# Vision tower with slice attention and expert layer: the final norm spread over VectorE, ScalarE and GpSimd

## The diff under test

The normalising passes move from VectorE to ScalarE, as scale times x plus shift, with a new small product shift = -mean x rstd on VectorE. The weights on GpSimd and the bias on VectorE become one instruction of 512 elements each, in place of two of 256. VectorE's steps are put in a new order over pairs p to p+3, and GpSimd's power runs two pairs ahead of its weights, in place of one.

```diff
 # GpSimd
             def last_weight(p, b):
                 pool.wait_ge(fin_normed, START + p + 1)
-                for i in range(2):
-                    two = x1e[:, b, 2 * i:2 * i + 2, 0:DIM]
-                    last = nc.gpsimd.tensor_tensor(two, two, wnorm[:, :, :], ALU.mult)
-                last.then_inc(fin_weighted, 1)
+                four = x1e[:, b, :, 0:DIM].rearrange("p (i t) d -> p i t d", i=2)
+                nc.gpsimd.tensor_tensor(four, four, wnorm[:, :, :].unsqueeze(1).to_broadcast([TT, 2, 2, DIM]),
+                                        ALU.mult).then_inc(fin_weighted, 1)
             inv_std(0, 0, fin_var_eps, fin_normed, fin_rstd)
+            inv_std(1, 1, fin_var_eps, fin_normed, fin_rstd)
             with pool.Fori(0, NPAIR // 2 - 1) as r:
                 for b in (0, 1):
-                    inv_std(2 * r + b + 1, 1 - b, fin_var_eps, fin_normed, fin_rstd)
+                    inv_std(2 * r + b + 2, b, fin_var_eps, fin_normed, fin_rstd)
                     last_weight(2 * r + b, b)
-            inv_std(NPAIR - 1, 1, fin_var_eps, fin_normed, fin_rstd)
             last_weight(NPAIR - 2, 0)
             last_weight(NPAIR - 1, 1)

 # VectorE
-            def last_norm(p, b):
-
-                dve.wait_ge(fin_done, START + p - 1)
-                norm_out(p, b, x1e[:, b], fin_rstd, fin_normed)
+            def last_stats(p, b):
+                for t in range(4):
+                    last = nc.vector.bn_stats(bnst[:, b, t, :], H[:, ds(p * 4 + t, 1), :]...)
+                last.then_inc(fin_stats, 1)
+
+            def last_meanvar(p, b):
+                dve.wait_ge(fin_stats, START + p + 1)
+                dve.wait_ge(fin_shift, START + p - 1)
+                nc.vector.memset(spare3[:, b:b + 1], 0.0)
+                for t in range(4):
+                    last = nc.vector.bn_aggr(mv[:, b, t, :], bnst[:, b, t, :])
+                last.then_inc(fin_meanvar, 1)
+
+            def last_eps(p, b):
+                dve.wait_ge(fin_meanvar, START + p + 1)
+                dve.wait_ge(fin_rstd, START + p - 1)
+                nc.vector.tensor_scalar(ve[:, b, :], mv[:, b, :, 1], EPS, None, ALU.add).then_inc(fin_var_eps, 1)
+
+            def last_shift(p, b):
+                dve.wait_ge(fin_rstd, START + p + 1)
+                dve.wait_ge(fin_normed, START + p - 1)
+                nc.vector.scalar_tensor_tensor(out=fshift[:, b, :], in0=mv[:, b, :, 0], scalar=-1.0, in1=rstd[:, b, :],
+                                               op0=ALU.mult, op1=ALU.mult).then_inc(fin_shift, 1)
 
             def last_bias(p, b):
                 dve.wait_ge(fin_weighted, START + p + 1)
-                for i in range(2):
-                    last = nc.vector.tensor_tensor(H[:, ds(p * 4 + 2 * i, 2), :], x1e[:, b, 2 * i:2 * i + 2, 0:DIM],
-                                                   bnorm[:, :, :], ALU.add)
-                last.then_inc(fin_done, 1)
-
-            def fin_stats_of(p, b):
-                stats(p, p, b, fin_stats, fin_meanvar, fin_var_eps, fin_rstd, fin_normed)
-            fin_stats_of(0, 0)
-            fin_stats_of(1, 1)
-            last_norm(0, 0)
-            with dve.Fori(0, NPAIR // 2 - 1) as r:
+                nc.vector.tensor_tensor(H[:, ds(p * 4, 4), :]..., x1e[:, b, :, 0:DIM]...,
+                                        bnorm[:, :, :].unsqueeze(1).to_broadcast([TT, 2, 2, DIM]),
+                                        ALU.add).then_inc(fin_done, 1)
+
+            def last_step(p, b, A=True, B=True, C=True):
+                if A:
+                    last_stats(p + 3, 1 - b)
+                if B:
+                    last_eps(p + 2, b)
+                if C:
+                    last_shift(p + 1, 1 - b)
+                last_bias(p, b)
+                if A:
+                    last_meanvar(p + 3, 1 - b)
+            last_stats(0, 0)
+            last_stats(1, 1)
+            last_meanvar(0, 0)
+            last_meanvar(1, 1)
+            last_eps(0, 0)
+            last_stats(2, 0)
+            last_eps(1, 1)
+            last_shift(0, 0)
+            last_meanvar(2, 0)
+            with dve.Fori(0, NPAIR // 2 - 2) as r:
                 for b in (0, 1):
-                    p = 2 * r + b
-                    fin_stats_of(p + 2, b)
-                    last_norm(p + 1, 1 - b)
-                    last_bias(p, b)
-            last_norm(NPAIR - 1, 1)
-            last_bias(NPAIR - 2, 0)
-            last_bias(NPAIR - 1, 1)
+                    last_step(2 * r + b, b)
+            ...                       # the last four steps, with A, B, C left off in turn
             dve.wait_ge(fin_done, START + NPAIR)

 # ScalarE
+            act.wait_ge(tower_added, START + 1 + LAYERS * NPAIR)
+            act.wait_ge(w_pl, 1)
+
+            def last_norm(p, b):
+
+                act.wait_ge(fin_shift, START + p + 1)
+                act.wait_ge(fin_done, START + p - 1)
+                for t in range(4):
+                    last = nc.scalar.activation(x1e[:, b, t, 0:DIM], H[:, ds(p * 4 + t, 1), :]...,
+                                                ACT.Identity, bias=fshift[:, b, t:t + 1], scale=rstd[:, b, t:t + 1])
+                last.then_inc(fin_normed, 1)
+            with act.Fori(0, NPAIR // 2) as r:
+                for b in (0, 1):
+                    last_norm(2 * r + b, b)
             act.wait_ge(w_dv, 3)
-            act.wait_ge(tower_added, START + 1 + LAYERS * NPAIR)
```

More of the change, by code:

```diff
@@ L51, in vit_slice_moe @@
         ve = sb("ve", [TT, 2, 4])
+        spare3 = sb("spare3", [1, 2])
         rstd = sb("rstd", [TT, 2, 4])
+        fshift = sb("fshift", [TT, 2, 4])
         half = sb("half", [TT, 4])
@@ L242, in vit_slice_moe @@
         fin_rstd = counter("fin_rstd")
+        fin_shift = counter("fin_shift")
         fin_normed = counter("fin_normed")
@@ L853, in norm_out @@
                 normalise(dst, p, b).then_inc(s_z, 1)
-            def last_norm(p, b):
-                dve.wait_ge(fin_done, START + p - 1)
-                norm_out(p, b, x1e[:, b], fin_rstd, fin_normed)
+            def last_stats(p, b):
+                for t in range(4):
+                    last = nc.vector.bn_stats(bnst[:, b, t, :], H[:, ds(p * 4 + t, 1), :].rearrange("p a d -> p (a d)"))
+                last.then_inc(fin_stats, 1)
[6 more added lines that the diff above has]
+                last.then_inc(fin_meanvar, 1)
@@ L870, in _ @@
-            fin_stats_of(1, 1)
-            last_norm(0, 0)
-            with dve.Fori(0, NPAIR // 2 - 1) as r:
-                for b in (0, 1):
-                    p = 2 * r + b
-                    fin_stats_of(p + 2, b)
-                    last_norm(p + 1, 1 - b)
-                    last_bias(p, b)
-            last_norm(NPAIR - 1, 1)
-            last_bias(NPAIR - 2, 0)
-            last_bias(NPAIR - 1, 1)
+                nc.vector.tensor_tensor(H[:, ds(p * 4, 4), :].rearrange("p (i t) d -> p i t d", i=2),
+                                        x1e[:, b, :, 0:DIM].rearrange("p (i t) d -> p i t d", i=2),
+                                        bnorm[:, :, :].unsqueeze(1).to_broadcast([TT, 2, 2, DIM]),
+                                        ALU.add).then_inc(fin_done, 1)
@@ L881, in _ @@
+            last_stats(2, 0)
[3 more added lines that the diff above has]
+            with dve.Fori(0, NPAIR // 2 - 2) as r:
+                for b in (0, 1):
+                    last_step(2 * r + b, b)
+            last_step(NPAIR - 4, 0)
+            last_step(NPAIR - 3, 1, A=False)
+            last_step(NPAIR - 2, 0, A=False, B=False)
+            last_step(NPAIR - 1, 1, A=False, B=False, C=False)
             dve.wait_ge(fin_done, START + NPAIR)
@@ L1226, in _ @@
                 gelu(g0 + NPAIR - 1, 1)
+            act.wait_ge(tower_added, START + 1 + LAYERS * NPAIR)
[4 more added lines that the diff above has]
+                for t in range(4):
+                    last = nc.scalar.activation(x1e[:, b, t, 0:DIM], H[:, ds(p * 4 + t, 1), :].rearrange("p a d -> p (a d)"),
+                                                ACT.Identity, bias=fshift[:, b, t:t + 1], scale=rstd[:, b, t:t + 1])
[3 more added lines that the diff above has]
+                    last_norm(2 * r + b, b)
             act.wait_ge(w_dv, 3)
-            act.wait_ge(tower_added, START + 1 + LAYERS * NPAIR)
             def first_x(p):
```

## The program it belongs to

```python
def layernorm(x, w, b):
    mu = jnp.mean(x, axis=-1, keepdims=True)
    var = jnp.mean(jnp.square(x - mu), axis=-1, keepdims=True)
    return (x - mu) * jax.lax.rsqrt(var + EPS) * w + b

for i in range(DEPTH):
    ...                       # attention and MLP, each added to h
h = layernorm(h, norm_w, norm_b)
h = jnp.concatenate([cls_tok rows, h], axis=1)
h = h + _L0_attn_ref(_layernorm(h), ...)
h = h + _L0_ffn_ref(_layernorm(h), ...)
```

## The kernel as it stood

| What | Value |
|---|---|
| Time, median of 3 runs | 7222.25 us (7220.35 to 7223.32) |
| The profiled execution's own time | 7220.73 us |
| Its span in the profile | 7218.9 us |
| Busy over the span | PE 90%, DVE 78%, ACT 60%, POOL 35% |
| The final norm, first statistics to end of last bias | 5538.60 to 5747.03 us |
| Busy in 5541.5 to 5752.0 us (210.5 us) | DVE 195.23, POOL 171.66, ACT 0.00, PE 4.16 us |

### One profiled run, no edit

The page is one execution under the profiler, slowest core; times in us unless marked ns, Lnnn a source line. Parts: engine busy times, 40 slices in busy tenths (PEclk is TensorE's granted clock), DMA queues, the critical chain, the costliest instruction groups (busy, mean ns, idle before and its releaser), DMA issues.

```text
span 7218.9 us, 212147 instructions
## 1 busy us (share of the span) xinstructions
PE 6506.2 (90%) x62893; PEld 5257.3 (73%) x62894; DVE 5665.5 (78%) x18268; ACT 4304.1 (60%) x8643; POOL 2498.2 (35%) x2251
## 2 busy tenths in 40 slices
PE   8999999998999999899999989999995099998654
PEld 8977777776777777677777767777764078887633
DVE  1288888787888888788888778888877888887543
ACT  0067777666777776677777557777763045554300
POOL 0032222263222226322222542222245744444622
PEclk9999999999999999999999989999998599998555
DMA  6644444203444430344443024444400000000011
GB/s 217 217 127 130 129 130 129 80 0 108 128 131 128 131 100 0 89 131 128 130 129 116 2 68 130 128 130 128 131 6 13 0 0 0 0 0 0 7 52 50
DMA packets 565778, 623.12 MB, mean 86 GB/s; under 512 B 84150, under 2 KB 515814, under 8 KB 565670
## 3 DMA queue, kind: packets, MB, share of 16 engines
q1 hardware_dynamic: 565670, 621.82, 29.0%
HBM read 400.77 MB, written 220.66 MB: 86 GB/s over the span
## 4 chain that ended last, share of the span: by engine, by line
PE 81%; SPq 5%; issue 4%; DVE 4%; ACT 4%; POOL 1%; DMA 1%; DVEq 0%; ACTq 0%; POOLq 0%
PE ps L1390 13%; PE ps L1365 12%; PE ps L1405 12%; PE ps L1542 5%; PE ps L1314 5%; PE ps L1431 3%; PE ps L1551 3%; PE ps L1446 3%; PE ps L1337 3%; SPq L448 3%; PE ps L1330 2%; PE ps L1332 2%; ACT U L1216 2%; PE ps L1594 2%; PE ps L1689 2%
## 5 line engine op out<-in xcount | busy, mean ns | idle before, releaser
L1141 ACT ACTIVATE U<-ps 99x396 f32<-99x396 f32 x4096 | 1992.9, 500 | 746.6 <-PE ps L1390 695.6
L704 DVE TENSOR_REDUCE mx<-ps 99x2 f32<-99x394 f32 x4096 | 2206.4, 563 | 237.3 <-PE ps L1365 206.3
L482 POOL TENSOR_TENSOR rstd<-ve,half 99x4 f32<-99x4 f32 x704 | 721.5, 1025 | 3427.0 <-DVE ve L675 2771.3
L1365 PE MATMUL ps<-QK 96*99 96x198 f32 x8192 | 1576.2, 285 | 11.6 <-DMA QK<-parts_d 7.6
L1390 PE MATMUL ps<-QK 112*99 112x198 f32 x8192 | 1573.7, 284 | 7.7 <-ACT QK L1131 3.7
L1365 PEld LDWEIGHTS ps<-QK 96*99 96x99 f32 x8192 | 1059.5, 168 | 335.6 <-issue 210.8
L1390 PEld LDWEIGHTS ps<-QK 112*99 112x99 f32 x8192 | 1041.8, 166 | 296.6 <-issue 147.3
L1405 PE MATMUL ps<-U 99*32 99x198 f32 (+1 forms) x16384 | 953.8, 339 | 0.5
L1405 PEld LDWEIGHTS ps<-U 99*32 99x32 f32 (+1 forms) x16384 | 392.5, 109 | 215.1 <-ACT U L1141 2.0
L1551 PE MATMUL ps<-w,U 128*99 128x128 f32 x4096 | 489.5, 273 | 0.0
L1551 PEld LDWEIGHTS ps<-w,U 128*99 128x99 f32 x4096 | 457.1, 167 | 1.2 <-issue 0.7
(11 more groups left out here) (171 smaller groups left out, 11191.5 us busy)
## 6 DMA issues: line engine op xcount, KB each, us to landing
parts_d<-parts SPq DMA_DIRECT2D x256, 792.0 KB, 3.3
QK<-parts_d SPq DMA_DIRECT2D x1536, 99.0 KB, 2.2
QK<-parts_d SPq DMA_DIRECT2D x3072, 49.5 KB, 2.1
U<-in_patches SPq DMA_DIRECT2D x128, 588.0 KB, 3.7
GB<-gbe_d SPq DMA_DIRECT2D x64, 99.0 KB
out_h<-OB SPq DMA_DIRECT2D x64, 99.0 KB
out_h<-OB SPq DMA_DIRECT2D x64, 97.0 KB
out_h<-OB SPq DMA_DIRECT2D x128, 1.0 KB
```

The source lines that it names most:

```text
L482: nc.gpsimd.tensor_tensor(rstd[:, b, :], ve[:, b, :], half[:, :], ALU.pow).then_inc(s_pw, 1)
L704: nc.vector.reduce_max(mx[:, qt, 2 * t:2 * t + 2], bank(S_BANK + u % 2, TT, W2).rearrange("p (e m) -> p e m", e=2)[:, :, 0:VT], AX.X).then ...
L1141: nc.scalar.activation(PT[:, v, :], bank(T_BANK + v % 2, TT, W2), ACT.Exp, scale=SCALE).then_inc(probs_ready, 1)
L1365: last = nc.tensor.matmul(ps[0:TT, S_BANK + u % 2, e * NT:(e + 1) * NT], QK[0:96, b, t, 0, jj * NT + qt * TT:jj * NT + (qt + 1) * TT], QK[ ...
```

## Forecast, written ahead of the run

The prediction took a closed chain between VectorE and GpSimd in the final norm as the bound: 4.54 us a pair for 3.22, 61 steps at 1.32 us more giving 80.5, so about 80 us more, 7302 us, range 7284 to 7318.

## Measured

Change in run time: +0.96%.

| | Before | After |
|---|---|---|
| Time, median | 7221.99 us (7220.35 to 7223.32) | 7290.93 us (7289.85 to 7292.34) |
| Ratio | | 1.0096, 95% interval [1.0078, 1.0113] |
| Span of the profiled execution | 7218.9 us | 7289.0 us |
| Final norm, first statistics to end of last bias | 208.4 us | 278.5 us |
| The rest of the span | 7010.5 us | 7010.5 us |

The kernel became 69 us slower, and all of it lies in the final norm: outside of it the two spans agree to 0.1 us. The window row of the kernel after (busy us and instructions of each engine, TensorE's granted clock, DMA) shows that no engine is the limit there.

A forecast was written before the change was run, and what follows sets the result against it.

The forecast's parts named there:

- The closed chain: Final norm: bias, mean/variance, statistics, eps, power, weights, next bias follow one another with hardly any overlap, 4.54 us a pair.
- The size of a step: Final norm, one pair: bias 0.65, statistics and mean/variance 1.31, eps to power 0.25, power 1.01, weights 1.27, hand-over 0.05; 4.54 us.
- statistics with mean/variance: VectorE's part of the step in the final norm, put at 1.31 us from the kernel before.
- The weights: GpSimd's 99x512 add with a broadcast row, put at 1.27 us since VectorE is idle then.
- hand-overs: Hand-over and loop overhead in each step of the final norm, put at about 0.05 us.
- The ends: Final norm: first bias about 1.3 us later; last two pairs, without power and statistics, give back about 1.3.
- ScalarE off the path: Final norm: ScalarE's four passes at 0.39 us fit in the slack of a whole step.
- VectorE's work at about 2.4 us a pair: Final norm: taking the normalising passes off VectorE should leave it about 2.4 us a pair.
- The other side: Final norm: weights and power run beside VectorE's work, GpSimd alone limits at 2.5 us a pair, 7176 us; chance of faster 0.04.

## Looking back

### Why the prediction was right, and where its sum was off

The main cause of the 69 us is the new order of the steps, and in it one place: GpSimd multiplies pair p by the weights only after it has raised pair p+2 to the power, that power waits for an eps which VectorE issues in the same step just ahead of the bias of p, and the bias waits for the weights. So bias, mean/variance, statistics, eps, power and weights follow one another, 4.36 us a pair where it was 3.22. With GpSimd's two lines exchanged alone the kernel took 7187.1 us in place of 7290.9; with the old order and all of the new operations it took 7219.0 us, the same as before the change (7221.3 us beside it). With the new order kept and only the eps moved ahead of the statistics, so that those drop out of the chain, it took 7261.7 us, and 7251.2 with mean and variance in PSUM besides.

- **The closed chain, as forecast.** The prediction's mechanism was that one step becomes a single chain with hardly any overlap. The profile shows it: VectorE 122, ScalarE 105 and GpSimd 137 us busy of 275, and both partners waiting for each other at every pair. The prediction said 7302 us in a range of 7284 to 7318; it came to 7290.9.
- **The size of a step, 4.54 us forecast, 4.36 measured.** From start to start the step is bias 0.62 us, mean/variance and statistics 1.12, eps 0.31, power 0.97, weights 1.34. Most of the difference is one term: statistics with mean/variance were taken from the gap of the kernel before as 1.31 us, and take 1.12 (0.35 from mean/variance to statistics, 0.77 from there to the eps). In the new order each works on another pair, and the gap between them is gone: the statistics begin 0.08 us before mean/variance ends in one step and 0.03 us after it in the next, and the eps 0.08 us before the statistics end, where in the kernel before mean/variance began 0.05 us after the end of the statistics, and the eps 0.03 us after that of mean/variance. The weights were put at 1.27 us and are 1.17, but the bias starts some 0.17 us after they end, more than the 0.05 that the sum had, without a row, for hand-overs; these two cancel by luck. Over 61 steps the difference of 0.19 us in this term is about 11 us, nearly all of what the forecast was too high.
- **The ends.** The prediction let the first bias come 1.3 us later and the last two pairs give that back. It came 1.1 us later, and nothing was given back (0.4 us more): the bias of pair 61 lasted 1.65 us in place of 0.69, as the weights of 62 ran beside it until 5812.1, 0.55 us before it ended, and the bias of 63 waited for weights that had waited for ScalarE's passes.
- **ScalarE off the path, as forecast.** A pass was put at 0.39 us and lasts 0.48, but passes overlap, and four take 1.65 us in place of 1.56. It made no difference: with every pass done twice the kernel took 7293.2 us, 2 more.
- **VectorE's work at about 2.4 us a pair** was too much: 122 us over the 63 pairs of the window is 1.9. The sum did not use it.
- **The other side, GpSimd alone as the limit with 7176 us.** With the weights ahead of the power it came to 7187 us, 2.66 us a pair and not 2.5, since ScalarE's passes then stood in a loop over two pairs, from shift through passes, weights, bias, mean/variance, statistics and eps to the next shift but one, that takes 5.32 us.

What no step of the prediction saw is why new operations in the old order bring nothing. They take work off VectorE (in the changed kernel it is busy for 122 us where it was 195), but with the old order its eps of 99x4 then stretched from 0.15 to a mean of 1.08 us, each time until GpSimd's weights ended. With mean and variance in PSUM, the same eps took 0.16 us and the kernel 7197.4 us in place of 7219.0. The Trainium skill, in "SBUF — State Buffer", section "SBUF: two separate sides", says that VectorE, in its two-port modes or with two inputs in SBUF against a GpSimd instruction that reads SBUF, shares an exclusive port pair with GpSimd, which whoever starts first keeps for its whole instruction. By that rule the shift, with two inputs in SBUF, waits for the weights, and the traces agree (weights end at 5644.98 us, the shift at 5645.00). The eps has one input in SBUF and falls under it only in a two-port mode; no trace shows the mode, but the eps waits in the same way (weights end at 5641.59 us, the eps at 5641.62). The rule also fits the weights of the kernel before: two instructions of 256 took 1.65 to 1.76 us where the bias had started 0.16 to 0.27 us ahead of them, and 1.31 us in the first pair, where no bias ran.

### What to carry to other kernels

When work is staggered over several pairs, write down for each wait in which step of the partner its release is issued. A wait for something from the same step, placed ahead of what the partner is waiting for, closes a loop, and then durations add up, however evenly the work is spread; exchanging two independent lines was worth 104 us here. Relieving VectorE of work brought nothing here while a small instruction left on it met a long one of GpSimd; look for a tiny instruction that ends each time with a large one of the other engine.

### What the runs showed of the hardware

- A fp32 tensor_scalar on 99x4 in SBUF lasted 1.00 to 1.15 us when it started 0.05 to 0.20 us after GpSimd's 99x512 tensor_tensor (1.18 us), and ended with it; with its input in PSUM it lasted 0.16 us in all of the nine places where it started during that instruction. A 99x4 shift with two inputs in SBUF, started 0.11 us after the same instruction, went from 1.08 to 0.14 us when one input was in PSUM. Statistics with one input in SBUF (0.87 us for four), started 0.25 us after it in the kernel with the weights ahead of the power, were not touched.
- The wait is inside the duration of the blocked instruction, and not idle time ahead of it, so it counts as busy: the blocked eps made up 47 us of VectorE's work in a window of 140.
- GpSimd's power can be blocked too: it grew from 1.01 to 1.54 us where the bias had started 0.02 us ahead of it, at every second pair of the old order with the new operations.
- The other way round it did not block: in the kernel with the weights ahead of it, each power in a window of 53 lasted 1.01 us and each bias 0.69 us, though the bias starts some 0.05 us after a power in one step and 0.21 us after one in the next. The rule of the Trainium skill, "SBUF — State Buffer", section "SBUF: two separate sides", would hold such a bias until the power ends; the trace does not show that, and the measurement decides.
- A pass on ScalarE, Identity with scale and bias on 99x128, lasted 0.48 us here, against 0.39 us of an Exp on 128x128 in the slice attention of the kernel before (at 5864.88 us). Why they differ was not tried.
